# Close, gate and expert stage of a one-core language-model tower, rewritten feature-major

### What does this kernel compute?

```python
h = embedding[ids] * mask(gates[ids])                  # [2048 tokens, 64]
x = ln(h)                                              # attention block's input
xl = ln(x) * ln_g + ln_b
x1, x2 = xl @ w1.T + b1, xl @ w2.T + b2
xc = conv3(x1) + hconv_b
xf, xb = mamba_2_layers(xc), flip(mamba_2_layers(flip(xc)))   # 4 blocks in all
#  a mamba layer ends in:  x = x + (y * silu(z)) @ outw.T
d = concat(xf, xb) @ down_w.T + down_b
d = (ln(d) * ln_g + ln_b) * x2
h = h + d @ w3.T + b3 + x
x3 = ln(h)                                             # expert block's input
logits = x3 @ gate_w.T
scores = softmax(top 6 of 64 logits)
lattice_out = sum_k scores_k * (x3 @ lattice[expert_k])
proj = lattice_out @ out_w.T + out_b
out = h + ln(x3 + proj) * g + b
```

### What was edited?

- Tokens get another order (half, partition, four tiles), so that a 128 x 512 tile holds 64 features of both halves of a sequence on its partitions. The chain from the down projection to the second LayerNorm runs in that layout; turns to token-major are left only for the gate and the end.
- The means are taken out of the weights once at the start (`set_up`: centred `down_c`, `w3_blk`, `outw_c`), and variances come from a matmul with `mean_blk` and from Ln and Exp over 128 x 512.
- The last block's output matmul goes: its weight is multiplied into `down` (`last_w`), and `yz` of the last block is written in reversed time.
- Features are stored to HBM and spread by 16 broadcast DMAs. Scores are spread by matmul into PSUM pairs; VectorE reads them there, and ScalarE copies them to SBUF for GpSimd.
- 40 products are VectorE's and 24 GpSimd's, in a fixed pattern; `close(0)` lies whole in slots 4 to 15 of the last unit.
- `h` and the parts of `w3` that do not depend on the mamba blocks are settled ahead, in the first unit's preparation.

```diff
-CLOSE = 6
+CLOSE_AT = {4: (1,), 5: (2, 3), 6: (4, 5), 7: (6, 7), 8: (8, 9), 9: (10,), 10: (11,), 11: (12,), 12: (13, 14),
+            14: (15, 16), 15: (17,)}
...
+        WHO = "DDPDDPDP"
+        dve_z = [m for m in range(NZ) if WHO[m % ND] == "D"]
+        pool_z = [m for m in range(NZ) if WHO[m % ND] == "P"]
+        CLOSE_DVE = {6: (YZ,), 9: (2,), 11: (5,), 15: (9,), 16: (11, 12), 20: (14,), 28: (17,)}
+        CLOSE_PE = {1: (YZ,), 3: (1,), 4: (3,), 7: (7,), 10: (10,), 16: (13,), 22: (15,)}
+        END_DVE, END_PE = {48: (4,), 50: (5,)}, {40: (0,), 42: (2,)}
...
         def factors(m):
-            return xrep[di], srep[ei], 2 * after
+            return xrep[m // NZB][m % ND], spread_pair[spread_no(m) % 2], srep[spread_no(m) % 2]
...
@@ sync
+                if k == 10:
+                    sp.wait_ge(x3_done, b + 1)
+                    for half in range(2):
+                        sp.dma_start(x3_hbm[b, :, half * H:(half + 1) * H],
+                                     c_x3[b][half * D:(half + 1) * D, :]).then_inc(x3_stored, 16)
+                if k == 13:
+                    sp.wait_ge(x3_stored, 32 * b + 32)
+                    for di in range(ND):
+                        sp.dma_start(xrep[b][di], x3_hbm[b, di * DS:(di + 1) * DS, :].unsqueeze(0)
+                                     .to_broadcast([ES, DS, T])).then_inc(xrep_in[di], 16)
...
@@ scalar
+            def keep_scores(r_):
+                if r_ >= 2:
+                    act.wait_ge(z_pool, made_before(pool_z, ND * (r_ - 1)))
+                for half in range(2):
+                    cols = slice(half * H, (half + 1) * H)
+                    act.wait_ge(rep_made, 2 * r_ + half + 1)
+                    nc.scalar.copy(srep[r_ % 2][:, cols], spread_pair[r_ % 2][:, cols]).then_inc(rep_kept, 1)
...
@@ vector
                 if k == 2:
-                    nc.vector.tensor_tensor(tiles(c_b[b]), tiles(p_bank[:, :]), row_of(R_DOWNB, J), ALU.add)
+                    dve.wait_ge(d_square, b + 1)
+                    nc.vector.scalar_tensor_tensor(by_tile(c_q[b]), in_time(p_bank[:, :]), coef[:, DOWNB:DOWNB + 1],
+                                                   by_tile(x2g[b][:, :]), ALU.add, ALU.mult).then_inc(d_scaled, 1)
+                if k == 5:
+                    nc.vector.tensor_tensor(p_bank[:, :], p_bank[:, :], c_r[b], ALU.mult).then_inc(hc_step, 1)
+                    dve.wait_ge(hc_step, 2 * b + 1)
+                    nc.vector.tensor_tensor(p_bank[:, :], p_bank[:, :], hpc[b][:, :], ALU.add).then_inc(hc_step, 1)
...
+            for m in range(NZ):
+                for k in CLOSE_DVE.get(m, ()):
+                    if k == YZ:
+                        slot(None, (BLOCKS - 1, 1), None, 3)
+                    else:
+                        close(1, k)
+                for k in END_DVE.get(m, ()):
+                    end(0, k)
+                if m in dve_z:
+                    x, scores, _ = factors(m)
+                    wait_factors(dve, m)
+                    nc.vector.tensor_tensor(zring[m % ZRING], x, scores[:, :], ALU.mult).then_inc(z_dve, 1)
...
@@ tensor, close
+                    for weight, src, part in ((down_c, xs[:, x_at(0, b):x_at(0, b) + T], 0), (last_w, yz, 1)):
+                        for half in range(2):
+                            last = nc.tensor.matmul(p_bank[half * D:(half + 1) * D, :], weight[:, :],
+                                                    src[:, half * H:(half + 1) * H], start=(part == 0), stop=(part == 1),
+                                                    tile_position=(0, half * D))
...
+                    nc.tensor.matmul(low_bank[:, :], mean_blk[:, :], c_sq[b], start=True, stop=True).then_inc(var_made, 1)
+                    pe.wait_ge(d_scaled, b + 1)
+                    nc.tensor.matmul(p_bank[:, :], w3_blk[:, :], c_q[b], start=True, stop=True).then_inc(y3_made, 1)
```

More of the change, by code:

```diff
@@ L134, in x_at, with is_last @@
     return (NB * (i % 2) + b) * T
-def out_step(unit):
-    return 4 if isinstance(unit[0], int) and unit[0] == BLOCKS - 1 else 7
+OUT_STEP = 7
+def is_last(unit):
+    return isinstance(unit[0], int) and unit[0] == BLOCKS - 1
 def run_slots(loop, slot, prepare, normalise, opening, close):
@@ L185, in rest_of_block @@
                     normalise((i + 1, 1), s)
[L186 to L190, removed]
+            else:
+                for k in CLOSE_AT.get(s, ()):
+                    close(0, k)
+        if not last:
+            for s in range(CUT):
+                slot((i + 1, 0), (i, 1), (i + 1, 1), s)
                 prepare((i + 1, 1), s)
-            else:
-                close_at(s + STEPS - CLOSE)
     with loop(0, BLOCKS - 1) as i:
@@ L280, in tower_kernel, with two @@
         sel_raw = cut(SPACK)
+        x2b, h_t = [cut(H) for _ in range(NB)], [cut(H) for _ in range(NB)]
         place[0] = after_xs
         lat = cut(NE * ND * D)
[L284 to L295, removed]
+        xrep = [[cut(T) for _ in range(ND)], dta + [xi[1], sz[1], brep[1], crep[1]]]
+        assert place[0] <= after_spare - T
+        zring = hst[0:ZRING]
+        srep = [hn[:, :], hst[6]]
+        def two(ap):
+            return [ap[:, 0:H], ap[:, H:T]]
+        old = [two(xs[:, x_at(1, b):x_at(1, b) + T]) for b in range(NB)]
+        spare_hi, spare_lo = two(hi[:, :].bitcast(F32)), two(lo[:, :].bitcast(F32))
+        c_sq, c_q = [old[0][0], old[1][0]], [old[0][1], old[1][1]]
+        c_r, c_x3 = [two(crep[0])[0], two(hst[7])[0]], [two(crep[0])[1], two(hst[7])[1]]
+        c_e, c_rest = [spare_hi[0], two(yz)[0]], [spare_hi[1], two(yz)[1]]
+        c_gw = spare_lo
+        gate_stack = [t[:, 0:T] for t in stack]
+        SET_COL, SET_DOWN, SET_COEF = 7, 13, 19
         def tiles(ap, w=D):
@@ L364, in tower_kernel @@
[L364 to L397, removed]
-        def factors(m):
-            b, n = divmod(m, NZB)
-            ei, di = divmod(n, ND)
-            after = max(SPREADS.index((b, NE + di)), SPREADS.index((b, ei))) + 1
-            return xrep[di], srep[ei], 2 * after
@@ L532, in slot @@
                 unit, t = (cur, s - 1) if s >= 1 else (prev, STEPS - 1)
-                if s < 0 or unit is None or (cur is None and s >= 1):
+                if s < 0 or unit is None:
                     return
@@ new lines, in _ @@
+            close(1, 2)
+            keep_scores(1)
+            close(1, 4)
+            close(1, 6)
+            close(1, 8)
+            keep_scores(2)
+            close(1, 11)
+            close(1, 14)
+            keep_scores(3)
+            close(1, 16)
+            keep_scores(4)
+            end(0, 1)
+            keep_scores(5)
+            end(0, 3)
+            end(0, 4)
+            keep_scores(6)
+            keep_scores(7)
+            end(1, 1)
+            end(1, 3)
+            end(1, 4)
@@ L1014, in close @@
                     dve.wait_ge(gate_step, g0 + 3)
-                    for c in range(J):
-                        last = nc.vector.match_replace(c_rest[b][:, c * D:(c + 1) * D], top[:, 8 * c:8 * c + 8],
-                                                       c_gate[b][:, c * D:(c + 1) * D], -BIG)
+                    for half, c, src in logits:
+                        j = half * TC + c
+                        last = nc.vector.match_replace(c_rest[b][:, j * D:(j + 1) * D], top[:, 8 * j:8 * j + 8], src, -BIG)
@@ L1036, in close @@
+                    nc.vector.tensor_tensor(tiles(c_gw[b]), tiles(c_e[b]), of_tile(stat_of(b, 10)), ALU.mult) \
+                        .then_inc(gate_step, 1)
+                if k == 14:
+                    for half, src in enumerate(prep_bank):
                         cols = slice(half * H, (half + 1) * H)
@@ L1070, in end @@
-                if k == 11:
-                    dve.wait_ge(end_step, e0 + 5)
-                    nc.vector.tensor_tensor(c_mean[b], c_a[b], h[:, mine], ALU.add).then_inc(out_ready, 1)
-            run_slots(dve.Fori, slot, prepare, normalise, opening, close)
-            for products, parts, closing, ends in FFN_STEPS:
-                for m in products:
-                    if m in dve_z:
-                        x, scores, after = factors(m)
-                        dve.wait_ge(rep_kept, after)
-                        if m >= ZRING:
-                            dve.wait_ge(z_used, m + 1 - ZRING)
-                        nc.vector.tensor_tensor(zring[m % ZRING], x, scores, ALU.mult).then_inc(z_dve, 1)
-                for k in closing:
-                    close(1, k)
-                for b, k in ends:
-                    end(b, k)
+                    for half, src in enumerate(end_bank[b]):
+                        dve.wait_ge(end_square, 2 * b + half + 1)
+                        nc.vector.tensor_tensor(tiles(two_halves(c_rest[b])[half]), tiles(src[:, 0:TC * D]),
+                                                row_of(R_FG, TC), ALU.mult).then_inc(end_step, 1)
@@ L1090, in _ @@
+            end(1, 4)
+            end(1, 5)
         @block.tensor
@@ L1095, in _ @@
```

(166 more changed lines are left out.)

469 lines of the change are left out of this document (260 added, 209 removed).

### What does the profiler show before the change?

How to read it: one execution, slowest core, us unless ns; L and a number is a source line. 1 busy time by engine, 2 the same in 40 slices (tenths; PEclk the granted TensorE clock), 3 DMA queues, 4 the chain that set the end, 5 groups by cost and what they waited for, 6 DMA issues and landing times. The chain is left out here.

```text
span 768.4 us, 5852 instructions
## 1 busy us (share of the span) xinstructions
PE 528.6 (69%) x1648; PEld 198.7 (26%) x1648; DVE 636.6 (83%) x510; ACT 381.0 (50%) x475; POOL 461.4 (60%) x201
## 2 busy tenths in 40 slices
PE   0099476876885876886887787766755577777754
PEld 0034122222231222222222222221233342233211
DVE  2752339999899899899889999999899549897996
ACT  2334657656667567377385577564322144144100
POOL 6200027976876966976876798796554205764671
PEclk9999777789799889689778889897766659998987
DMA  8300366975775775676686597596343000000000
GB/s 127 10 0 14 83 145 151 236 171 149 189 181 136 206 187 143 174 174 158 167 208 145 147 220 174 142 228 161 109 122 97 0 1 0 1 0 1 0 14 15
DMA packets 26980, 88.09 MB, mean 115 GB/s; under 512 B 4817, under 2 KB 5457, under 8 KB 26833
## 3 DMA queue, kind: packets, MB, share of 16 engines
q1 hardware_dynamic: 26448, 87.33, 44.7%
q0 software_dynamic: 512, 0.53, 2.1%
HBM read 72.64 MB, written 4.72 MB: 101 GB/s over the span
## 5 line engine op out<-in xcount | busy, mean ns | idle before, releaser
L538 POOL TENSOR_TENSOR arena<-arena 128x1024 f32<-128x1024 f32 x128 | 304.0, 2380 | 133.0 <-DVE arena L945 130.6
L945 DVE TENSOR_TENSOR_SCAN arena<-arena,u 128x1024 f32<-128x1024 f32 x128 | 292.5, 2285 | 10.4
L1226 PE MATMUL u<-stack,sel 128*128 128x512 f32 x256 | 120.0, 557 | 106.8 <-DVE arena L945 106.5
L703 ACT ACTIVATE arena<-arena,a_cur 128x1024 f32<-128x1024 f32 x128 | 145.3, 1145 | 85.0 <-DMA arena<-dl_hbm 84.4
L932 DVE TENSOR_TENSOR u<-u,arena 128x1024 f32<-128x1024 f32 x128 | 154.8, 1209 | 33.4 <-PE u L1226 33.4
L555 POOL TENSOR_TENSOR arena<-arena 128x1024 f32<-128x1024 f32 x25 | 77.2, 3109 | 75.3 <-ACT arena L769 52.6
L1226 PEld LDWEIGHTS u<-stack,sel 128*128 128x128 f32 x256 | 48.9, 228 | 218.1 <-DVE arena L945 193.8
L1201 PE MATMUL y<-arena,cst 128*32 128x512 f32 x512 | 77.3, 679 | 9.1 <-POOL arena L538 9.1
L1083 DVE TENSOR_TENSOR arena<-arena 128x1024 f32<-128x1024 f32 x39 | 74.4, 1953 | 8.3 <-ACT arena L769 7.0
L427 POOL TENSOR_TENSOR arena<-arena 64x1024 f32<-64x1024 f32 x7 | 16.5, 2362 | 75.4 <-ACT arena L630 75.4
L1316 PE MATMUL p_bank<-arena 128*64 128x512 f32 x128 | 34.1, 671 | 16.4 <-DVE arena L1083 16.4
(11 more groups left out here) (211 smaller groups left out, 766.6 us busy)
## 6 DMA issues: line engine op xcount, KB each, us to landing
arena<-dl_hbm SPq DMA_DIRECT2D x128, 512.0 KB, 4.6
dl_hbm<-arena SPq DMA_DIRECT2D x8, 512.0 KB, 4.6
stack<-hi SPq DMA_DIRECT2D x16, 256.0 KB, 3.8
stack<-lo SPq DMA_DIRECT2D x16, 256.0 KB, 5.7
arena<-arena SPq DMA_DIRECT2D x8, 256.0 KB, 4.5
wraw<-in_wpack SPq DMA_DIRECT2D x4, 385.5 KB, 6.4
arena<-in_lattice SPq DMA_DIRECT2D x1, 1024.0 KB, 6.0
arena<-in_spack SPq DMA_DIRECT2D x1, 768.0 KB, 6.2
```

The costliest lines, as they stand in the source:

```text
L538: nc.gpsimd.tensor_tensor(hst[t % H_RING], hst[t % H_RING], crep[unit[1]], ALU.mult).then_inc(hc_done, 1)
L703: nc.scalar.activation(dta[t % A_RING], dta[t % A_RING], ACT.Exp, scale=a_cur[:, g:g + 1]).then_inc(dta_ready, 1)
L945: nc.vector.tensor_tensor_scan(hst[s % H_RING], dta[s % A_RING], u_pair[s % 2][:, :], 0.0, ALU.mult, ALU.add).then_inc(scan_done, 1)
L1226: last = nc.tensor.matmul(u_pair[t % 2][:, half * H:(half + 1) * H], sel[:, SEL + g * P:SEL + (g + 1) * P], stack[b][:, o:o + H], start=Tr ...
```

### How fast was the old version?

| what | value |
|---|---|
| time, median of 3 | 772.92 us (772.44 to 776.95) |
| time of the profiled execution | 770.25 us |
| its span in the profile | 768.4 us |
| TensorE matmul busy | 528.6 us (69%) |
| VectorE busy | 636.6 us (83%) |
| ScalarE busy | 381.0 us (50%) |
| GpSimd busy | 461.4 us (60%) |
| granted TensorE clock, mean | 0.832 of full speed |

### Faster or slower?

New time over old: 0.918, so faster.

The changed kernel takes 709.12 us (median of 4, 704.03 to 715.45) against 772.68 us for the kernel before (median of 4, 765.42 to 776.95): a ratio of 0.918, 95% interval 0.908 to 0.929. Timed again beside the experiments it took 711.87 us against 774.66 us, ratio 0.923 (0.915 to 0.931). The profiled execution took 704.03 us with a span of 702.2 us, so 66.2 us of span went.

The account below looks back on a forecast made before the run. TensorE was to bound the stretch after the scans: 600 + 3 (opening) + 3 (first spread) + 88 (TensorE) + 3 (stalls) + 8 (end) = 705 us of span, with time 2 to 4 us above: 708 us, range 694 to 730.

Parts of the forecast that it names:

- VectorE's products were to fall: Expert products: 40 on VectorE fall from 78 to about 49 us, 24 on GpSimd from 75 to about 60 us.
- no engine was said to be full: Kernel before, after the last scan: VectorE busy 9.3 of 20 us from 600 us, TensorE 15.3 us from 700 us.
- The products were to start right after the last scan: After the last unit's scans: products start at once, with 3 us added for the first score spread.
- The wait that this removes: Between last scan and first product in the kernel before: some 40 us of waiting for sequence 0's closing.
- The opening was to be 3 us longer: Start of the kernel: set-up and settling of h add about 3 us on the path.
- no net gain in the last unit: Last unit's scans: no net gain, since as much closing work of VectorE lies between scans.
- The last scan was put at 603 us: End of the scans: 600 us plus 3 us for the longer opening.
- TensorE was to bound the stretch: Stretch of products: TensorE bounds with 88 us (products 34.1 + 34.1, spreads 7, closing and end 13), plus 3 us stalls.
- the 91 us of the forecast: Stretch of products: 88 us of TensorE work plus 3 us of handover stalls.
- A shorter end: After the last products: an end of about 8 us against some 12 us.
- the closing made VectorE wait: Slots 4 to 15: waits of about 6 us per piece, 70 us more, about 778 us; slower by over 1% 0.02.
- A lower TensorE clock: Full TensorE tail: a lower clock, 0.59 in one stretch, was the likelier harm, some 15 us.

### Why was the prediction right?

Forecast were 708 us, with 694 to 730 us as the range; measured 709.12 us. The main cause of the 64 us is that VectorE and GpSimd stopped slowing each other in the expert products (with VectorE's score operand put back in SBUF alone, the stretch of products took 118.0 us instead of 96.2), and that these products start 2.9 us after the last scan instead of 30.8. Times of altered kernels below stand beside the kernel that they alter, timed with them on the same chip: 711.87 us for the changed kernel, 767.41 us for the kernel before.

- VectorE's products were to fall from 78 to about 49 us, GpSimd's from 75 to about 60. Right: 47.3 and 57.5 us. It is the largest single piece: with the changed kernel's VectorE reading the scores from SBUF again, and nothing else undone, a VectorE product took 2.0 to 2.3 us instead of 1.21, a GpSimd product 3.0 instead of 2.4, and the kernel went from 711.87 to 734.78 us. The kernel before shows it from the other side: with its 25 GpSimd products given to VectorE it got faster, 749.58 us against 767.41 us. The SBUF operands cost this when both engines work, not VectorE's arithmetic. The Trainium skill, page "SBUF — State Buffer", section "Who interferes with whom", says that a VectorE instruction with two SBUF inputs contends with a GpSimd instruction that reads SBUF; these runs agree, at 1.95 us against 1.21 us.
- After the last scan no engine was said to be full in the kernel before. This was misread: VectorE was busy 19.7 of 20 us from 700 to 720 us, and 112.0 of the stretch's 126.4 us, 40 us of that only because GpSimd worked beside it (an estimate: with GpSimd idle its 39 products would have taken 47.6 us instead of 74.4, and its other steps took 23.9 instead of 37.6). The sum did not suffer, as it took VectorE's products at their short time.
- The products were to start right after the last scan, with 3 us for the first spread. Right: 2.9 us. The wait that this removes was put at some 40 us and measured 30.8. With sequence 0's closing put behind the scans again the first product came 27.2 us after the last one, and the kernel took 721.89 us against 711.87 us. The gain is less than the gap, as the closing costs 12.7 us between the scans of the last unit. The place alone would not have done it: the old closing packed into the same unit took 782.70 us against 767.41 us, with the last unit's scans 19 us longer and 6.8 us of output matmuls still between the last scan and the first product.
- The opening was to be 3 us longer, with no net gain in the last unit. The opening: 3.5 us, right. The last unit: 66.1 against 68.4 us, nearly right. The last scan was put at 603 us and ended at 596.0 and 598.0 us in two executions, and at 604.4 us in one whose program is the same up to there; the 5 to 7 us by which this term was high lie within what executions of one program differ.
- TensorE was to bound the stretch, with 88 us of work and 3 us of stalls. This is the weak term: TensorE worked 84.4 us, and the stretch was 95.5 us, so 11 us were waits, not 3. Its 84.4 us are near the 88 partly by luck: the product matmuls took 62.6 us where 68.2 were put down, and its other work besides the spreads (closing, end, the last scans' sums) 16.5 us where 13 were. Nor does TensorE alone set the pace: 32 more spread matmuls, 8.0 us of its time, lengthened the time from the last scan on by 3.1 us. It is full in one part of the stretch (27 us of 27). Of its waits 7.5 us lie before that part, where the first products start and sequence 1's closing is mixed in, and 3.6 us behind it, where VectorE does sequence 0's end between products. That the stretch came out 4.5 us longer than the 91 us of the forecast was set off by the earlier scans, so that the total is nearer than its parts is luck.
- A shorter end, 8 us against 12. Right: 7.8 against 11.7 us.
- It was to end slower if the closing made VectorE wait about 6 us at each of its pieces. It did not: the last unit's scans took 66.1 us against 68.4 before. Something of the kind did happen to the old closing when that was packed so: VectorE waited 0.6 to 4.2 us at four of its places.
- A lower TensorE clock in the full stretch was called the likelier harm. It did not come: the granted clock in the stretch of products was 0.92, against 0.90 before.

Of the 66 us of span, the trace puts 31 in the stretch of products, 28 in the gap before it, 4 in the end and 4 in start and scans together. Of the 31 the runs show 22 as the scores' place (96.2 against 118.0 us); in the kernel before, making all products on VectorE shortened the stretch by nearly the same, from 126.4 to 103.4 us. The other 9 us, from fewer and shorter closing steps, fewer feature copies on ScalarE and DMA in place of feature matmuls, were not told apart.

### What carries over to other kernels?

When VectorE and GpSimd share a list of elementwise products, look at the mean of one product before counting on two engines: if it is well above its least time, put one operand of VectorE's in PSUM where it can be had for nothing, or try GpSimd's share on VectorE. (In the changed kernel, with the scores in PSUM, this last was not tried.) A dependent chain of small steps belongs under long steps of another unit, but only once it is short enough to hand over in the time that these give; moving a long chain there costs what it was to save. And trebling a small part of one engine's work tells better than its busy share what its work is worth: with TensorE 88% busy in the stretch, 8.0 us more of work cost 3.1 us.

### What did the runs show of the hardware?

In the kernel before, GpSimd's help with the products was worth less than nothing (749.58 us without it, 767.41 us with it). A 128x1024 fp32 product took GpSimd 2.35 us at least and VectorE 1.21 us; with all operands in SBUF the longest VectorE product was 3.40 us and the longest GpSimd one 3.43 us, near the sum of the two least times (3.56), which fits one waiting for the other to finish, not a shared rate. So each product on GpSimd may hold VectorE up for longer than VectorE would have needed for it. Short instructions are hit too, as in the changed kernel during sequence 0's end (start us, us, instruction). Of four VectorE instructions of 128x256, all with both inputs in SBUF, the two that overlap little or nothing of a GpSimd product took 0.42 us each; the two in the middle took 2.46 and 2.57 us, and each ended 0.2 to 0.3 us after one of the two GpSimd products that run from 672.38 to 677.24 us:

```profile
672.38 4.86 POOL L573 TENSOR_TENSOR arena<-arena,hn 128x1024 f32<-128x1024 f32 x2 [0.19 <-PE u L1469]
672.05 0.42 DVE L1148 TENSOR_TENSOR hi<-hi,small 128x256 f32<-128x256 f32 x1
672.58 2.46 DVE L1154 TENSOR_TENSOR lo<-hi,h 128x256 f32<-128x256 f32 x1
674.96 2.57 DVE L1148 TENSOR_TENSOR hi<-hi,small 128x256 f32<-128x256 f32 x1
677.56 0.42 DVE L1154 TENSOR_TENSOR lo<-hi,h 128x256 f32<-128x256 f32 x1
```

A spread matmul that follows another at once cost about 0.25 us (8.0 us for 32), though its record shows a mean of 0.41 to 0.47 us: the records of matmuls in a row overlap, and the mean of one is not its price there.
